# Six attention and feed-forward layers: the feed-forward expansion, its gelu and both function-table loads at the front of a slot, and a new order of the row maxima, the turn of P and the gate on VectorE

## The diff under test

On TensorE the turn of the normalized rows (`turn_xn`) goes ahead of the first projection, with its wait for the copied windows now always in place, and the expansion goes from the second to the first of the four steps j of a slot. On ScalarE `copy_xn` goes ahead of the first square; the load of the gelu table, the gelu and the load of the exponential table follow the first steps, where they stood behind the second, the third and the fourth. On VectorE both row maxima go behind the first rotation, the turn of P and the gate between the second and the third. On GpSimd both exponential biases go to the start of the slot, ahead of the normalization of P.

```diff
 # TensorE, slot
+                    if t == 2 and j == 0 and live(i - 2):
+                        turn_xn(i - 2, g)
                     if live(i):
                         project(i, t, j, full)
                     if live(i, t, 2) and j == 0:
                         scores(*lagged(i, t, 2), (4, 5, 6, 7))
-                    if t == 2 and j == 0 and live(i - 2):
-                        turn_xn(i - 2, g, full)
...
-                    if f and j == 1:
+                    if f and j == 0:
                         expand(*f, g, full)
 # ScalarE, slot
                 for j in range(4):
+                    if t == 2 and j == 0 and live(i - 2):
+                        copy_xn(i - 2)
                     if live(i):
                         square(i, t, j)
-                    if t == 2 and j == 0 and live(i - 2):
-                        copy_xn(i - 2)
+                    if f and j == 0:
+                        load_table(3 * f[0] + f[1], 0)
                     if live(i, t, 1):
                         copy_qk(*lagged(i, t, 1), j)
...
+                    if f and j == 0:
+                        gelu(*f)
                     if f and j == 1:
-                        load_table(3 * f[0] + f[1], 0)
-                    if f and j == 2:
-                        gelu(*f)
-                if f:
-                    load_table(3 * f[0] + f[1], 1)
+                        load_table(3 * f[0] + f[1], 1)
 # VectorE, slot
                     rotate(i, t, 0)
+                if live(i, t, 2):
+                    for e in range(2):
+                        row_max(*lagged(i, t, 2), e)
+                if live(i):
                     rotate(i, t, 1)
-                if live(i, t, 2):
-                    row_max(*lagged(i, t, 2), 0)
+                if live(i, t, 3):
+                    turn_p(*lagged(i, t, 3))
+                if f:
+                    gate(*f)
                 if live(i):
                     rotate(i, t, 2)
                     rotate(i, t, 3)
-                if live(i, t, 2):
-                    row_max(*lagged(i, t, 2), 1)
-                if f:
-                    gate(*f)
                 if t == 1 and live(i - 3):
                     add_ffn(i - 3)
-                if live(i, t, 3):
-                    turn_p(*lagged(i, t, 3))
 # GpSimd, slot
+                if live(i, t, 2):
+                    for e in range(2):
+                        exp_bias(*lagged(i, t, 2), e)
                 if live(i, t, 3):
                     normalize_p(*lagged(i, t, 3))
                 for j in range(4):
                     if live(i):
                         add(i, t, j)
-                    if j % 2 == 0 and live(i, t, 2):
-                        exp_bias(*lagged(i, t, 2), j // 2)
```

More of the change, by code:

```diff
@@ L1183, in fold_values, with turn_xn @@
                 last.then_inc(fm_mm, 1)
-            def turn_xn(i, g, full):
+            def turn_xn(i, g):
                 pe.wait_ge(xnd, i + 1)
-                if full:
-                    wait(pe, xw_ev, done(g))
+                wait(pe, xw_ev, done(g))
                 for t in range(NT):
```

## What the kernel has to compute

```python
for i in range(DEPTH):                      # DEPTH = 6, HEADS = 16, DIM_HEAD = 64, WINDOW = 32
    x = attn_layer(shift_tokens(x), Wqkv[i], q_scale[i], k_scale[i], Wo[i]) + x
    x = ffn_layer(shift_tokens(x), ln_g[i], ln_b[i], W1[i], b1[i], W2[i], b2[i]) + x

def attn_layer(x, Wqkv, qs, ksc, Wo):
    q, k, v = split(x @ Wqkv, 3)            # then 16 heads of 64
    q, k = l2norm(q) * qs, l2norm(k) * ksc
    q = q * cos * scale + rotate_half(q) * sin * scale
    k = k * cos / scale + rotate_half(k) * sin / scale
    sim = where(mask, -big, einsum(q, k of this and the previous window of 32) * 8)
    return einsum(softmax(sim), v) @ Wo

def ffn_layer(x, g, bln, W1, b1, W2, b2):
    a, gate = split((normalize(x) * g + bln) @ W1 + b1, 2)
    return a * gelu(gate) @ W2 + b2
```

## Baseline

| what | before |
|---|---|
| time, median of 3 (lowest to highest) | 2087.13 us (2084.67 to 2092.01) |
| profiled execution: its time, span | 2089.83 us, 2088.0 us |
| TensorE (PE) busy, share of the span | 1892.4 us, 91% |
| ScalarE (ACT), VectorE (DVE), GpSimd (POOL) busy | 1619.8, 1597.1, 1371.2 us (78%, 76%, 66%) |
| granted TensorE clock over the span | 0.985 |
| rotation L1412, count and mean | x384 (four a slot, so 96 slots), 1218 ns |
| turn of P L1490 and gate L1505 on DVE, mean from 1200 to 1473 us | 1233 ns, 740 ns |
| row maximum L1473 on DVE, exponential bias L1594 on POOL, mean from 1200 to 1473 us | 680 ns, 208 ns |
| function table loads L1365 on ACT | x144, 1283 ns |

### One profiled run, no edit

The page is one execution under the profiler, slowest core; times in us unless marked ns, Lnnn a source line. Parts: engine busy times, 40 slices in busy tenths (PEclk is TensorE's granted clock), DMA queues, the critical chain, the costliest instruction groups (busy, mean ns, idle before and its releaser), DMA issues. The chain is left out here.

```text
span 2088.0 us, 60804 instructions
## 1 busy us (share of the span) xinstructions
PE 1892.4 (91%) x23634; PEld 1265.3 (61%) x23634; DVE 1597.1 (76%) x3047; ACT 1619.8 (78%) x4069; POOL 1371.2 (66%) x2364
## 2 busy tenths in 40 slices
PE   5899999679999999999999999999999999999984
PEld 4456555446666666666666666666665666666662
DVE  5566777578888788788878787888888888878862
ACT  3676676268888888888888888888888888888884
POOL 0565555278777777777767777777776777777750
PEclk9899999889999999999999999999999999999998
DMA  4200000100001000010000010000100000000000
GB/s 125 77 1 1 1 1 1 42 2 2 7 17 48 7 2 7 17 48 3 7 7 17 6 45 7 7 17 3 49 7 7 5 15 7 7 7 3 7 7 25
DMA packets 53046, 35.15 MB, mean 17 GB/s; under 512 B 35716, under 2 KB 48392, under 8 KB 51992
## 3 DMA queue, kind: packets, MB, share of 16 engines
q1 hardware_dynamic: 50152, 29.00, 4.9%
q10 hardware_dynamic: 2608, 2.26, 0.4%
HBM read 23.88 MB, written 1.09 MB: 12 GB/s over the span
## 5 line engine op out<-in xcount | busy, mean ns | idle before, releaser
L1412 DVE TENSOR_TENSOR b_rot<-bank,tab 128x1024 f32<-128x1024 f32 x384 | 467.4, 1218 | 286.3 <-ACT b_sq L1290 281.1
L1557 POOL TENSOR_TENSOR b_qk<-b_rot 128x512 f32<-128x512 f32 x384 | 487.4, 1280 | 7.5 <-DVE b_rot L1412 7.0
L1318 ACT ACTIVATE b_pr<-bank,b_nb,b_rn 128x64 f32<-128x64 f32 x1536 | 460.7, 405 | 4.3 <-POOL b_nb L1594 3.3
L1081 PE MATMUL bank<-W,b_xT 128*128 128x512 f32 x768 | 406.3, 611 | 13.2 <-ACT b_zT L1309 4.3
L1159 PE MATMUL bank<-b_vo,b_zT 128*128 128x128 f32 x3072 | 363.8, 277 | 10.2 <-ACT b_gel L1326 3.2
L1159 PEld LDWEIGHTS bank<-b_vo,b_zT 128*128 128x128 f32 x3072 | 350.4, 192 | 25.7 <-issue 25.6
L1290 ACT ACTIVATE b_sq<-bank 128x512 f32<-128x512 f32 x384 | 229.8, 598 | 164.9 <-PE bank L1081 162.6
L1570 POOL TENSOR_TENSOR b_nt<-b_rn 128x32 f32<-128x32 f32 (+2 forms) x294 | 70.7, 241 | 350.1 <-DVE b_rn L1442 334.8
L1095 PEld LDWEIGHTS bank<-ident,b_qk 128*128 128x128 f32 x1536 | 185.5, 141 | 164.6 <-issue 150.8
L643 POOL TENSOR_TENSOR pr<-pr,rinv 128x128 f32<-128x128 f32 (+3 forms) x256 | 175.0, 723 | 141.6 <-DVE rinv L866 141.6
L1095 PE MATMUL bank<-ident,b_qk 128*128 128x128 f32 x1536 | 235.2, 276 | 5.0 <-POOL b_qk L1586 4.0
(11 more groups left out here) (175 smaller groups left out, 3046.5 us busy)
## 6 DMA issues: line engine op xcount, KB each, us to landing
W<-in_L_ffn_Wqkv SPq DMA_DIRECT2D x6, 1536.0 KB, 6.6
bias<-bias_rows SPq DMA_DIRECT2D x4, 1024.0 KB, 9.6
W<-in_L_ffn_Wo SPq DMA_DIRECT2D x6, 512.0 KB, 7.1
b_xs<-y SPq DMA_DIRECT2D x24, 128.0 KB
b_xs<-y SPq DMA_DIRECT2D x24, 127.0 KB
out<-x SPq DMA_DIRECT2D x4, 256.0 KB, 2.4
WF<-in_L_ffn_W SPq DMA_DIRECT2D x3, 341.0 KB
b_WF_odd<-in_L_ffn_W SPq DMA_DIRECT2D x3, 341.0 KB
```

The lines of the kernel that those rows point to most:

```text
L1081: pe.matmul(PJ[j % 2][:, :], xT[:, WIN + t * P:WIN + (t + 1) * P], cols(W, i, WSZ, O_QKV + 512 * j, 512), start=True, stop=True).then_inc( ...
L1318: last = act.activation(pr[:, t % 2, q, e, :], SC[e][:, 2 * WIN * q:2 * WIN * (q + 1)], ACT.Exp, bias=nb[:, e, q:q + 1], scale=rn[:, t, h: ...
L1412: dve.tensor_tensor(rot2[:, j, :, :].rearrange("p k (h d) -> p k h d", d=DH), PJ[j % 2][:, :].rearrange("p (h d) -> p h d", d=DH).unsqueez ...
L1557: pool.tensor_tensor(halves(qk[:, t % 2, j, :]), halves(rot2[:, j, 0, :]), halves(rot2[:, j, 1, :])[:, :, ::-1, :], ALU.add).then_inc(adde ...
```

## On the chip

New time over old: 0.9719, so faster.

The changed kernel takes 2027.89 us (median, 2025.41 to 2031.48), against 2088.78 us for the kernel before over the same comparison: 60.9 us less, ratio 0.9719 with a 95% interval of 0.9704 to 0.9733.

A forecast was written before the change was run, and what follows sets the result against it. TensorE was taken to set the pace, held up by ScalarE in FFN slots. With the new loop, slots of 16.6 to 16.7 us for 17.06 over 96 slots gave about 38 us less: 2049 us, between 2020 and 2085.

The forecast's parts named there:

- TensorE sets the pace: In the layers TensorE is the limit; in FFN slots ScalarE's late exponentials delay its masks, 0.70 us a slot.
- the bound of the gain: Upper bound from removing the masks' wait for the exponentials: 96 slots at 0.70 us, 67 us.
- the exponentials would start some 1.5 us earlier: On ScalarE, table loads and gelu fall into waits for projections; exponentials start after the last copy of k.
- the wait would vanish by ScalarE's move: TensorE's masks would no longer wait for ScalarE's exponentials, 0.70 us a slot, once these start earlier.
- a new loop: GpSimd's 8.5 us from seeds to P, then VectorE's 7.3 us to new seeds: about 16.1 us a slot with hand-overs.
- the moments: Layer norm's moments add 1.5 us to the loop where they stand, partly absorbed by the long slot behind.
- hand-overs: Passing work between GpSimd and VectorE, added to their 8.5 and 7.3 us to reach about 16.1 us a slot.
- The slot of before: Slot length before the change, put at 17.06 us, against which the new 16.6 to 16.7 us was set.
- the same sum: Slot of 16.6 to 16.7 us for 17.06, so 0.4 us in 96 slots: about 38 us less.
- The way to a slower kernel: Loop stretched to 17.3 us, VectorE idling at P's turn every slot, mixing late: about 2110 us; chance of slower 0.15.

## Looking back

### Why the prediction was right in its direction and wrong in a term

The main cause: in three of four slots TensorE stood still for about 0.9 us, waiting until ScalarE's exponentials had read the banks that the next masks write. The load of the exponential table stood right in front of them. With the load moved ahead, this wait fell from 68.7 to 7.9 us over the span, the three slots fell from 16.59-16.83 to 15.65-15.89 us, and the kernel from 2088.8 to 2027.9 us. With this one load put back, everything else changed, the kernel took 2096.0 us: the whole gain was gone.

- That TensorE sets the pace, that the masks' wait for the exponentials holds it up, and that the load is to blame: this step held. Its size held as well: 0.70 us a slot over 96 slots, 67 us, was given as the bound of the gain, and 60.9 us came.
- That the exponentials would start some 1.5 us earlier, since the load falls into time in which ScalarE waits: it was 1.1 us. Against the start of the output product they end at 5.89 us where they ended at 7.00 us. Only part of the load fell into waiting time; the square behind it started as soon as the load was through, and the last two squares and copies moved back. The 1.1 us were enough by a hair: the exponentials end as the mixing (the product of P with the values) ends.
- That the wait would vanish by ScalarE's move: the wait did, nearly, but not the time. With TensorE's and ScalarE's new order alone it fell to 18.3 us, and the kernel took 2081.6 us, only 7.8 us less than before. The mixing then waited 0.65 us in the FFN slots for the turn of P (the transposition of the softmax weights), which stood on VectorE behind the second row maximum (0.68 us) and the gate (0.74 us). The prediction counted VectorE's reordering as a cost alone; it is the other half of the gain. Early maxima and biases added to TensorE's and ScalarE's order gave 2027.5 us, all of it; the early gate added instead gave 2050.7 us (the maxima were not tried without their biases). Neither half is worth much without the other (VectorE's and GpSimd's alone: 6.5 us): once the exponentials are early, the turn of P is the next thing that is too late for TensorE. The prediction did not see this wait; that the change held its cure was luck, as far as the prediction goes.
- That a new loop (seeds, Newton steps, k, P on GpSimd; turn of P, gate, two rotations, sums of squares, seeds on VectorE) would take back 0.3 us a slot, and so 29 of the 67 us: this is the term that was wrong. It was put at 16.1 us, and 1.5 us more with the moments. In the changed kernel GpSimd's part takes 8.19 us from the seeds at 1215.13 us to P at 1223.32 us, and VectorE's 7.02 us from the turn at 1223.76 us to the next seeds at 1230.78 us: 15.21 us in a slot of 15.65 us. In this slot the turn of P does not wait for GpSimd; the 0.44 us between the two parts are slack. The prediction's parts summed to 15.8 us, and hand-overs were added on top. The rows of one engine overlap a little (the gate starts at 1224.92 us, before the turn ends at 1225.00 us), so the sum was already too long. The moments cost next to nothing where they stand (15.71 us for a slot with them, 15.65 us without), and the contraction slot behind them takes TensorE 17.3 us anyway.
- The slot of before from which the prediction subtracted was too long as well. It took 17.06 us, a stretch of 273 us divided by the 16 slots that begin in it. From the first mask product of these 16 slots to that of the next, 1211.55 to 1482.06 us, it is 16.91 us a slot. With 16.65 us a slot for the new loop, the same sum would have given 25 us and not 38 us, further from the 60.9 us.
- What the loop does cost was measured: with the turn of P behind the rotations again, and everything else as changed, the kernel took 2017.1 us, 11 us less. So the early turn took back 11 us and not 29 us, and nearly all of it in the slots in which GpSimd builds tables, those behind them, and a few at both ends of the pipeline; the ordinary slots are the same with it and without it.
- The way to a slower kernel, VectorE idling at the turn of P in every slot, did not come: VectorE waited there 41 times in 96 slots, 76.9 us in all, more than half of these times in contraction slots, of which an ordinary one takes 17.3 us with this wait and without it.
- A new wait that the prediction did not have: in the new order of TensorE and ScalarE the fourth projection waits for the second rotation, 16.0 us in 71 times. What removing it would give was not tried.

The load itself is as the Trainium skill has it in "ScalarE: Activation LUTs", section "What ACT_TABLE_LOAD costs": about 1283 ns, and the trace's mean is 1283 ns. The same section of the Trainium skill adds a drain of about 1380 ns to each switch. This trace shows none: in an FFN slot after, a copy ends at 1207.42 us, the load starts at 1207.44 us, and the next square, behind the load and its 1 x 1 operation, starts at 1208.84 us. The switch cost 1.42 us here, and the measured figure is the one to count with in this kernel.

### What to carry to other kernels

When a switch of function tables has to be made once a stage on a busy engine, place it as far as possible where that engine waits for another one anyway, and not right in front of the work whose end others wait for. Before counting a removed wait as gain, look at the wait behind it: here, with the first wait gone, the second one left a gain of 0.25 to 0.40 us of the 0.93 us in each FFN slot, and the move of the load without VectorE's new order gave an eighth of the whole (7.8 of 60.9 us). A sum of durations around a loop that comes within a few per cent of the slot decides nothing by itself: here 16.1 us was forecast and 15.21 us measured, in a slot of 15.65 us. Rows of one engine can overlap, so their sum needs no hand-overs on top, and slack in a neighbouring slot can absorb a term that stands in one slot only. A slot's length is read from one of its instructions to the same one of a later slot, not from the width of the window.

### What the runs showed of the hardware that was not expected

How exactly a pipeline of five engines repeats: eight slots of the same kind (t = 3) that begin between 1004 and 1480 us of the changed kernel took 15.64 to 15.65 us each, and the ordinary contraction slots 17.31 us both in the changed kernel and in the one with the turn of P put back. So within these profiles a difference of a tenth of a microsecond that comes back in every batch is not noise, and its cause can be looked for in the rows.
